# The middle stage turns queries and keys with transposes and takes the three-part split off TensorE; the second attention's skewed bias loads sit one tile further behind their stores

**Trace summary.** How to read it: one execution, slowest core, us unless ns; L and a number is a source line. 1 busy time by engine, 2 the same in 40 slices (tenths; PEclk the granted TensorE clock), 3 DMA queues, 4 the chain that set the end, 5 groups by cost and what they waited for, 6 DMA issues and landing times. The chain is left out here.

```text
span 3288.0 us, 73209 instructions
## 1 busy us (share of the span) xinstructions
PE 3025.1 (92%) x28756; PEld 1362.1 (41%) x28756; DVE 2536.8 (77%) x4696; ACT 2316.9 (70%) x4177; POOL 336.5 (10%) x1109
## 2 busy tenths in 40 slices
PE   9768999999999999998899699999999999999888
PEld 6412333333333333333676344444444454545343
DVE  7687999999999999992676686877777676868345
ACT  3237888888888888887454377777777777786755
POOL 1021000000000000001665100000000010101000
PEclk9879999999999999999999699999999999999999
DMA  5520101010101010001134998989898988888311
GB/s 194 188 67 11 43 11 43 11 37 18 32 23 29 26 27 28 11 2 37 40 122 156 309 299 279 306 279 296 271 300 269 298 271 296 279 288 304 107 62 39
DMA packets 340087, 469.21 MB, mean 143 GB/s; under 512 B 27968, under 2 KB 314656, under 8 KB 337184
## 3 DMA queue, kind: packets, MB, share of 16 engines
q1 hardware_dynamic: 337696, 464.26, 43.8%
q0 software_dynamic: 2048, 0.27, 0.1%
HBM read 249.16 MB, written 214.70 MB: 141 GB/s over the span
## 5 line engine op out<-in xcount | busy, mean ns | idle before, releaser
L593 DVE TENSOR_REDUCE b_MX<-b_pS 128x2 f32<-128x1024 f32 x1024 | 1204.7, 1220 | 132.6 <-PE b_pS L483 121.7
L576 ACT ACTIVATE b_PT<-b_pST 128x512 f32<-128x512 f32 x2048 | 1064.7, 601 | 221.7 <-PE b_pST L512 221.6
L1016 DVE TENSOR_REDUCE f_MX<-f_pS 128x1 f32<-128x512 f32 (+3 forms) x896 | 468.6, 583 | 90.4 <-PE f_pS L878 45.9
L991 ACT ACTIVATE f_PT<-f_pST 128x768 f32<-128x768 f32 (+3 forms) x480 | 339.3, 717 | 248.9 <-PE f_pST L936 245.5
L994 ACT ACTIVATE f_PT<-f_pST 128x1024 f32<-128x1024 f32 (+2 forms) x448 | 370.7, 864 | 61.7 <-PE f_pST L878 60.9
L1022 DVE CUSTOM_DVE_ANT_0 f_BD<-f_pS,f_BD 128x384 f32<-128x384 f32 (+2 forms) x512 | 254.7, 529 | 142.3 <-PE f_pS L876 69.5
L980 ACT ACTIVATE f_BD<-f_BD,f_MR 128x384 f32<-128x384 f32 (+2 forms) x512 | 261.9, 589 | 23.2 <-POOL f_MR L867 21.8
L525 PE MATMUL b_pO<-b_PT,V_first 128*32 128x512 f32 x2048 | 266.7, 597 | 0.0
L525 PE MATMUL b_pO<-b_PT,b_V 128*32 128x512 f32 x2048 | 265.2, 594 | 0.2 <-ACT b_PT L576 0.2
L936 PE MATMUL f_pST<-ident,f_BD 128*128 128x128 f32 x1440 | 241.4, 278 | 12.7 <-ACT f_BD L980 12.3
L512 PE MATMUL b_pST<-QS_first,KS_first 98*32 98x512 bf16 (+1 forms) x3072 | 237.4, 385 | 0.2
(11 more groups left out here) (238 smaller groups left out, 4107.1 us busy)
## 6 DMA issues: line engine op xcount, KB each, us to landing
f_BD<-RS SPq DMA_DIRECT2D x128, 768.0 KB, 5.6
PS<-f_BD SPq DMA_DIRECT2D x112, 768.0 KB, 7.1
RS<-f_RB SPq DMA_DIRECT2D x128, 512.0 KB, 6.8
f_REL<-PS SPq DMA_DIRECT2D x128, 512.0 KB, 8.9
QKS<-a_PARTS SPq DMA_DIRECT2D x32, 384.0 KB, 4.4
QKS<-m_PARTS SPq DMA_DIRECT2D x32, 384.0 KB, 4.4
QS_first<-QKS SPq DMA_DIRECT2D x288, 32.0 KB, 2.1
QS_first<-QKS SPq DMA_DIRECT2D x144, 64.0 KB, 5.5
```

The source lines that it names most:

```text
L576: nc.scalar.activation(PT[s % PTS][:, h, :], pST[n % ST_BANKS][:, :], ACT.Exp).then_inc(st_taken, 1)
L593: nc.vector.tensor_reduce(part, pS[n % S_TILES][:, :, :], AX_X, ALU.max).then_inc(item_taken, 1)
L991: nc.scalar.activation(PT[s % PTS][:, 2 * hh:2 * hh + 2, cols], pST[hh][:, :, cols], ACT.Copy).then_inc(exp_done, 1)
L1016: nc.vector.tensor_reduce(MX[g % 2][:, h, 3 - cc:4 - cc], bank[:, 0:width], AX_X, ALU.max).then_inc(item_taken, 1)
```

**Timings so far.**

| quantity | value |
|---|---|
| time, median of 3 runs | 3290.29 us (3276.83 to 3296.81) |
| the profiled execution's own time | 3289.84 us |
| its span | 3288.0 us |
| PE busy | 3025.1 us (92%) |
| DVE busy | 2536.8 us (77%) |
| ACT busy | 2316.9 us (70%) |
| POOL busy | 336.5 us (10%) |
| bytes moved by DMA | 469.21 MB |

**Task.**

```python
x = _layernorm(x + _L0_attn_ref(x, ...))   # 16 heads of 16, rotary positions, full softmax attention
x = _layernorm(x + _L0_ffn_ref(x, ...))    # tree of 255 sigmoid gates, 256 leaf values
x = _layernorm(x + _L1_attn_ref(x, ...))   # causal, with relative keys and values:
#   att = q @ k.T * scale + q . embk[rel],  y = softmax(att) @ v + softmax(att) . embv[rel]
#   rel = clip(t - s, 0, ...): 256 relative positions, farther ones share the last
x = _layernorm(x + _L1_ffn_ref(x, ...))    # per-feature 1 -> 16 -> 1 networks
```

**Modification.** In the middle stage, the turning of a query and key tile becomes four transposes instead of accumulating matmuls, and the matmul against minus the identity is gone with its constant. VectorE now subtracts the head, from PSUM into a new buffer REST in SBUF (two of them), at the start of the next period and so ahead of the layer norm's additions; ScalarE takes the middle part from REST, behind its transposed copies and not first in the period; GpSimd makes the last part from REST and the middle part behind its square roots, and its loop runs to the stage's last period, ahead of the filling of two rows of KS. In the relative attention, the queue's order within a unit changes: bias store t now follows probability store t, and the load that reads bias t back comes behind store t + 1.

```diff
@@ relative_attention_stage, sync
-                if probs:
-                    store_probs(p + 1, 0)
+                for t in range(4):
+                    if probs:
+                        store_probs(p + 1, t)
+                    if bias:
+                        store_bias(p + 2, t)
+                        if t >= 1:
+                            load_bias(p + 2, t - 1)
                 if bias:
-                    store_bias(p + 2, 0)
-                if probs:
-                    store_probs(p + 1, 1)
-                if bias:
-                    load_bias(p + 2, 0)
-                    store_bias(p + 2, 1)
-                if probs:
-                    store_probs(p + 1, 2)
-                if bias:
-                    load_bias(p + 2, 1)
-                if probs:
-                    store_probs(p + 1, 3)
-                if bias:
-                    store_bias(p + 2, 2)
-                    store_bias(p + 2, 3)
-                    load_bias(p + 2, 2)
-                    load_bias(p + 2, 3)
+                    for t in range(3, 4):
+                        load_bias(p + 2, t)
@@ middle_stage
-        MINUS = sb("MINUS", [P, P], BF16)
+        REST = [sb(f"REST{i}", [P, 4, P]) for i in range(2)]
@@ gpsimd
-            for p in range(PROJ, OUT + T):
+            for p in range(PROJ, PERIODS):
...
-                pool.wait_ge(guessed, r + 1)
+                if p > HALVES:
+                    pool.wait_ge(lo_ready, p - HALVES)
+                if sums:
+                    pool.wait_ge(guessed, r + 1)
...
+                if 0 <= p - HALVES < T:
+                    n = p - HALVES
+                    for s, k, i in sums:
+                        pool.wait_ge(shifted[s], k + 1)
+                    pool.wait_ge(mid_ready, n + 1)
+                    nc.gpsimd.tensor_tensor(part(n, 2), REST[n % 2][:, :, :], part(n, 1), ALU.subtract).then_inc(lo_ready, 1)
@@ tensor
                 if n >= 2:
-                    pe.wait_ge(lo_ready, n - 1)
+                    pe.wait_ge(rest_ready, n - 1)
                 for ch in range(4):
-                    ins = nc.tensor.matmul(pT[n % 2][:, ch * P:(ch + 1) * P], QKR[n % 2][:, ch * P:(ch + 1) * P], ident[:, :],
-                                           start=(ch == 0), stop=(ch == 3), skip_group_check=True)
+                    ins = nc.tensor.transpose(pT[n % 2][:, ch * P:(ch + 1) * P], QKR[n % 2][:, ch * P:(ch + 1) * P], ident[:, :])
                 ins.then_inc(turned, 1)
-
-            def take_hi_off(n):
...
-                nc.tensor.matmul(turned_of(n), MINUS[:, :], part(n, 0), start=False, stop=True, skip_group_check=True).then_inc(hi_off, 1)
...
-                if live(QKV):
-                    take_hi_off(p - QKV)
@@ scalar
             def second_part(n):
-                act.wait_ge(hi_off, n + 1)
-                nc.scalar.activation(part(n, 1), turned_of(n), ACT.Copy).then_inc(mid_ready, 1)
-
-            nc.scalar.activation(MINUS[:, :], ident[:, :], ACT.Copy, scale=-1.0).then_inc(minus_made, 1)
+                act.wait_ge(rest_ready, n + 1)
+                nc.scalar.activation(part(n, 1), REST[n % 2][:, :, :], ACT.Copy).then_inc(mid_ready, 1)
+
...
-                if live(HALVES):
-                    second_part(p - HALVES)
...
                     copy("y", p - X2_T, qkv_ready)
+                if live(HALVES):
+                    second_part(p - HALVES)
                 if live(QKV):
                     first_part(p - QKV)
@@ vector
-            def third_part(n):
-                dve.wait_ge(mid_ready, n + 1)
-                nc.vector.tensor_tensor(part(n, 2), turned_of(n), part(n, 1), ALU.subtract).then_inc(lo_ready, 1)
+            def take_hi_off(n):
+                dve.wait_ge(hi_ready, n + 1)
+                if n >= 2:
+                    dve.wait_ge(lo_ready, n - 1)
+                nc.vector.tensor_tensor(REST[n % 2][:, :, :], turned_of(n), part(n, 0), ALU.subtract).then_inc(rest_ready, 1)
...
                 live = lambda lag: 0 <= p - lag < T
+                if live(HALVES):
+                    take_hi_off(p - HALVES)
...
                     split_v(p - QKV)
-                if live(HALVES):
-                    third_part(p - HALVES)
                 if live(TREE):
```

More of the change, by code:

```diff
@@ L1057, in middle_stage @@
     tr_ready, tr_copied = sem(pre + "tr_ready"), sem(pre + "tr_copied")
-    weights_made, weights_taken, minus_made = sem(pre + "weights_made"), sem(pre + "weights_taken"), sem(pre + "minus_made")
+    weights_made, weights_taken, rest_ready = sem(pre + "weights_made"), sem(pre + "weights_taken"), sem(pre + "rest_ready")
     logits_ready, gates_ready, leaves_ready = sem(pre + "logits_ready"), sem(pre + "gates_ready"), sem(pre + "leaves_ready")
@@ L1065, in middle_stage @@
     qk_ready, qkv_ready, rot_ready, v_taken = sem(pre + "qk_ready"), sem(pre + "qkv_ready"), sem(pre + "rot_ready"), sem(pre + "v_taken")
-    turned, hi_ready, hi_off = sem(pre + "turned"), sem(pre + "hi_ready"), sem(pre + "hi_off")
+    turned, hi_ready = sem(pre + "turned"), sem(pre + "hi_ready")
     mid_ready, lo_ready, x_kept = sem(pre + "mid_ready"), sem(pre + "lo_ready"), sem(pre + "x_kept")
@@ L1243, in turn @@
                 if n >= 2:
-                    pe.wait_ge(lo_ready, n - 1)
+                    pe.wait_ge(rest_ready, n - 1)
                 for ch in range(4):
-                    ins = nc.tensor.matmul(pT[n % 2][:, ch * P:(ch + 1) * P], QKR[n % 2][:, ch * P:(ch + 1) * P], ident[:, :],
-                                           start=(ch == 0), stop=(ch == 3), skip_group_check=True)
+                    ins = nc.tensor.transpose(pT[n % 2][:, ch * P:(ch + 1) * P], QKR[n % 2][:, ch * P:(ch + 1) * P], ident[:, :])
                 ins.then_inc(turned, 1)
-            def take_hi_off(n):
-                if n == 0:
-                    pe.wait_ge(minus_made, 1)
-                pe.wait_ge(hi_ready, n + 1)
-                nc.tensor.matmul(turned_of(n), MINUS[:, :], part(n, 0), start=False, stop=True, skip_group_check=True).then_inc(hi_off, 1)
             pe.wait_ge(fetched, 16 * len(wt))
```

**Effect.** The edit saved 1.0% of the run time.

The changed kernel takes 3252.67 us (median of 6, 3247.2 to 3260.68), the kernel before in the same comparison 3288.39 us: ratio 0.9898, 95% interval 0.9883 to 0.9914, or 35.7 us less. The forecast was 3274 us, 16 us less: the direction and the range held, the size did not. The ratio lies just over 1% faster, to which the forecast gave a chance of 0.10, and its interval reaches to both sides of that line.

What follows compares the result with a forecast made beforehand. The prediction took TensorE to bound both the middle stage and the relative attention. Savings of 12 us in the middle stage and 4 us in the relative attention made 16 us, giving 3274 us, range 3250 to 3295.

Steps and rivals of the forecast that it cites:

- 12 and 4: Predicted savings: 12 us in the middle stage and 4 us off the relative attention's waits for skewed bias loads.
- TensorE sets the pace of the middle stage: Middle stage, full pipeline: TensorE busy all 80 us of a stretch, 7.1 us a tile, 6.4 after losing 0.69 us.
- GpSimd's added subtraction becomes a second limit: Middle stage: GpSimd gains about 1.4 us, reaching 6.1 us a tile before waiting for VectorE; 6.6 to 6.8 us a tile expected.
- One price for all 32 tiles: Middle stage: TensorE saves 0.69 us a tile, 22 us over 32 tiles if nothing else takes over.
- The longer tail: End of the middle stage: a few microseconds longer, because GpSimd fills the rows of KS only behind the last part.
- TensorE limits the relative attention and the queue can only touch 17.6 us of bias waits: Relative attention: TensorE stays the limit; queue order directly touches VectorE's 17.6 us in eight bias-load waits; 4 us off.
- The worry that the loads set back by one tile come too late: Relative attention, in the strongest slower case (about 3313 us, with 7.5 us tiles): later loads add another 10 us of waits.

**Why the direction was right and the size half of what came.**

The main cause of the 35.7 us is the middle stage, where TensorE set the pace and lost work: alone, that part of the change made the kernel 18 us faster (3287.1 to 3269.1), and the stage went from 270.1 to 250.6 us. The second cause is the transfer queue of the relative attention: its new order alone took off 11 us (3287.1 to 3276.1), and that stage went from 1300.0 to 1285.7 us. The forecast had 12 and 4, so both terms were too small, the second by a factor of about three. By the medians the two add up to 29 us; the product of their ratios, 0.9904, lies inside the interval of the full change (0.9883 to 0.9914), so no further cause is shown.

**TensorE sets the pace of the middle stage: right.** It was busy in all 80 us of a stretch before and is after. From one tile's turn to the next it was 7.16 us before, 6.94 us in the changed kernel with only the turns put back to matmuls, and 6.57 us in the full change. Each step is what TensorE's rows lose: 0.22 us of the matmul with minus the identity, then 0.37 us of the turn and the logits behind it. With the turns put back, the kernel took 11.1 us longer. So of the stage's gain some 11 us come from the transposes and the rest, 9.5 us in the stage's length, from the matmul with minus the identity and the work that moved.

**GpSimd's added subtraction becomes a second limit: wrong, and the first step that failed.** The forecast worked out 22 us from TensorE and then gave 10 of them back, with 6.6 to 6.8 us a tile, because GpSimd would come to 6.1 us a tile before its waits, near the pace, and the tail would grow. The tile's 6.57 us is close to that range, but the reason was another: since the matmul turns alone made each tile 0.37 us longer, TensorE still set the pace. The subtraction of 512 elements took 1.159 us where 1.4 was estimated from a 256-wide addition of 0.735, whose types differ too. GpSimd's busy time rose from 52.79 to 70.31 of 80 us, 5.8 us in a tile of 6.57, and its waits took it up. Its waits for VectorE, from 1620 to 1780 us before and from 1620 to 1760 us after, show where the room came from:

```profile
POOL m_VAR L1167 <- DVE m_DEV L1404: 56.7, 23, 3.1
```

```profile
POOL m_VAR L1160 <- DVE m_DEV L1395: 13.2, 20, 1.0
```

Each start of the roots had some 2.5 us of waiting ahead of it before and 0.7 after. The new work went into waiting time that the forecast should have counted as room; in the full pipeline every tile took 6.56 or 6.57 us. The Trainium skill (GPSIMD Engine Reference, "Elementwise — side-by-side cycle accounting") states about 2.6 cycles an element for an elementwise operation with two inputs; at the 1.2 GHz of the same section an estimate for 512 elements is 1.11 us, and the trace's 1.159 us agrees with it.

**One price for all 32 tiles: wrong in its parts, right in its sum.** The forecast took 0.69 us for every tile, ahead of its discount. In the full pipeline a tile went from 7.16 to 6.57 us, only 0.59, since the matmuls behind the transposes are 0.09 us slower to get through than behind matmuls: 13.0 us over the first 22 steps from one tile's turn to the next. In the drain, the last nine steps, it was more: 51.7 us before and 44.0 after, 7.7 us less or 0.86 a tile. TensorE's timeline of a late period before, then of one after:

```profile
1784.76 1.09 PE L1246 MATMUL m_pT<-ident,m_QKR 128*128 128x128 f32 x8
1786.53 0.39 PE L1254 MATMUL m_pT<-m_PARTS,m_MINUS 128*128 128x512 bf16 x1 [0.69 <-ACT m_PARTS L1315]
1786.76 1.03 PE L1225 MATMUL m_pB<-m_WL,m_lT 128*128 128x256 f32 x4
```

```profile
1770.85 0.60 PE L1245 MATMUL m_pT<-ident,m_QKR 128*128 128x128 f32 x4
1771.28 1.03 PE L1224 MATMUL m_pB<-m_WL,m_lT 128*128 128x256 f32 x4
```

Before, once the logits have run out, nothing stands between the turn and the minus matmul, and TensorE idles 0.69 us until ScalarE has made the head. From the start of the turn to the leaves' product it was 2.00 us, and is 0.43 us. Over the whole stage that made 21 us in the full change, so the 22 us ahead of the discount were good, in part by luck: one part fell short of 0.69 us a tile, the other went beyond it. The drain's extra gain was in no term of the forecast.

**The longer tail: nearly nothing.** From the last turn to the first copy of the next stage it was 11.0 us before (1806.7 to 1817.7) and 11.8 after (1786.8 to 1798.6).

**TensorE limits the relative attention and the queue can only touch 17.6 us of bias waits: half right, and the second step that failed.** TensorE was busy 1194.1 of the stage's 1300.0 us before and 1186.6 of 1286.2 after. The waits were the right place, but the 4 us were given without a sum: 8.8 of the 17.6 us of waits went, and the stage lost 14.3 us with the order alone, as a wait can cost more than its own length. The clearest case lies near 2400 us of the kernel before. First VectorE's row that waited and TensorE's behind it, then busy times by stretches of 2 us (length, then busy us of PE, PEld, DVE, ACT and POOL, the granted clock, the DMA share, GB/s):

```profile
2399.65 0.56 DVE L1022 CUSTOM_DVE_ANT_0 f_BD<-f_pS,f_BD 128x384 f32<-128x384 f32 x1 [1.79 <-DMA f_BD<-RS]
2400.27 1.09 PE L876 MATMUL f_pS<-f_KS,f_QS 96*128 96x384 bf16 x2 [1.45 <-DVE f_MX L1022]
...
2404.03 0.66 PE L876 MATMUL f_pS<-f_KS,f_QS 96*128 96x512 bf16 x2
```

```profile
2398.00:2400.00 2.00, 0.82 (x9) 0.17 (x9) 0.35 (x1) 0.00 (x0) 0.00 (x0) 1.00 1.06 379
2400.00:2402.00 2.00, 1.59 (x5) 0.88 (x6) 1.97 (x10) 0.00 (x0) 0.00 (x0) 0.69 0.96 396
2402.00:2404.00 2.00, 2.00 (x8) 1.22 (x7) 1.56 (x3) 1.09 (x2) 0.58 (x3) 0.50 0.84 147
2404.00:2406.00 2.00, 2.00 (x20) 1.16 (x18) 1.53 (x4) 1.72 (x4) 0.00 (x0) 0.96 0.90 290
```

The same matmuls in the full change:

```profile
2376.39 0.55 PE L866 MATMUL f_pS<-f_KS,f_QS 96*128 96x384 bf16 x2
...
2378.27 0.38 PE L866 MATMUL f_pS<-f_KS,f_QS 96*128 96x512 bf16 x1
```

VectorE waits 1.79 us for the load, TensorE idles 1.45 us behind it, and then runs at the lower level of its clock (0.50, 1.2 GHz): the matmuls from 2400.27 to 2404.03 take 3.76 us, and 1.88 us in the full change (2376.39 to 2378.27), where the clock was 1.00. That unit took 48.81 us; after, without the wait and with the clock at 1.00 throughout the same place, 45.72. Four units of the kernel before with such waits, 7.5 us together, were 12.3 us longer than 45.73 us. Three of the four have a half-clock stretch; the fourth, at a clock of 1.00 throughout, is 1.6 us longer for 1.8 us of waits.

Why the load came late shows in the queue. Before and then after, at the same place, with VectorE's division for an earlier unit as the common mark:

```profile
2360.30 0.26 DVE L1038 RECIPROCAL f_REC<-f_pS 128x16 f32<-128x16 f32 x1
...
2366.12 4.60 SPq L807 DMA_DIRECT2D f_REL<-PS  x4
...
2381.54 0.56 SPq L781 DMA_DIRECT2D RS<-f_RB  x1
2382.50 0.33 SPq L798 DMA_DIRECT2D PS<-f_BD  x1
2394.20 0.37 SPq L790 DMA_DIRECT2D f_BD<-RS  x1
```

```profile
2337.92 0.26 DVE L1028 RECIPROCAL f_REC<-f_pS 128x16 f32<-128x16 f32 x1
...
2340.49 2.41 SPq L807 DMA_DIRECT2D f_REL<-PS  x4
...
2353.88 0.56 SPq L781 DMA_DIRECT2D RS<-f_RB  x1
2354.84 0.33 SPq L798 DMA_DIRECT2D PS<-f_BD  x1
2355.28 0.56 SPq L781 DMA_DIRECT2D RS<-f_RB  x1
2366.03 0.38 SPq L790 DMA_DIRECT2D f_BD<-RS  x1
```

The store takes about 12 us to land in both. But before it was issued 21.2 us behind the mark, after 16.0 us, since the queue had got through the bias loads ahead and the four REL loads at 5.0 us behind the mark (2342.90) and not at 10.4 us (2370.72); and the second store now leaves while the first is under way. So the load is issued 28.1 us behind the mark instead of 33.9, and VectorE, which asked for it at 37.6 before, no longer waits. Over the whole stage the queue's own waits before and then after (waiter, releaser: us in total, times, longest):

```profile
SPq L790 <- DMA RS<-f_RB: 498.2, 125, 12.6
...
SPq L781 <- DVE f_RB L1012: 27.4, 15, 2.9
```

```profile
SPq L790 <- DMA RS<-f_RB: 304.8, 72, 12.4
SPq L781 <- DVE f_RB L1002: 297.5, 65, 12.8
```

The waits in front of a load, for its own store, fell from 498.2 to 304.8 us. The queue does not wait less in all: its waits in front of a store, for VectorE's copy, rose from 27.4 to 297.5 us. What changed is where it stands. That standing in front of loads costs time is borne out by the opposite order: with each load directly behind its store these waits came to 933.7 us and the kernel took 3466.8 us, 214 more than with the full change. That a wait in front of a store costs less is argued from these rows and was not tested by itself.

**The worry that the loads set back by one tile come too late: did not happen.** With the order alone changed, all but two of the eight waits went, and the relative attention lost 14.3 us.

What stays open: the first unit of the relative attention, up to VectorE's first division, went from 71.6 to 68.5 us, while the waits for bias loads in it fell only from 10.1 to 8.8 us. And most units of the last block of queries take about 48.0 or 49.6 us, in the traces of before and after by whether a half-clock stretch falls into them; their sum moved by less than 3 us from that of before (376.0 to 381.2 us in the kernel before, the full change, its two parts alone and the full change with matmul turns; 382.7 with the loads directly behind their stores). What brings on a half-clock stretch there, with no wait for a bias load, is not shown.

**What to carry to other kernels.**

When work moves to an engine with idle time, compare its busy time after the move with the new period; its waits for an engine that keeps up are room, not load, and a discount for crowding needs a row that shows crowding. A wait that stops TensorE can have two prices, its length and a half-clock stretch behind it: here four units with 7.5 us of waits were 12.3 us longer. On one queue in order, put other transfers between a store and the load that reads it back, and judge an order by how long the queue stands in front of its loads and by when each load is issued, not by how early a load is placed or by the queue's waits in all.

**What the runs showed of the hardware.**

- A 128 x 128 float32 turn against the identity holds TensorE 0.22 us as an ordinary matmul (two matmuls each, 0.90 us for four) and 0.11 us as a transpose (0.44 us for four). The granted clock was 1.00 in the full pipeline with either.
- Four 255-wide float32 matmuls took 0.95 us directly behind transposes of another operand and 0.86 us behind ordinary matmuls; that took a fifth off the gain of the transposes.
- GpSimd's subtraction of 128 x 512 float32 and bfloat16 operands into bfloat16 took 1.159 us, a 128 x 256 addition in float32 0.735 us.
- A DMA store of 512 KB landed in 6.8 us (the median of the kernel before). The seven that the queue issued just behind thirteen loads of keys, values and queries took 12.2 to 13.9 us, the others at most 10.5.
